# POOL asks for the rows of a tile, from tile 4 on, only when PE has transposed the tile three before

## The chip, the core and the metric

One core of a Trainium2 chip runs the whole program. The metric is device time in microseconds of one execution. Three runs of the kernel before took 96.12, 96.22 and 96.27 us; the median is 96.22.

## What is computed

A recommender head for 2,048 pairs of a user and an item. The pair's two embeddings of 32 values are joined, go through two layers of 128 with relu, and the head gives 1,250 probabilities. The head's input is the one-hot vector of the item beside the 128 hidden values, so that half of the head's product is just one column of its weights, picked by the item.

```
all_embed = concatenate([users_emb_w[users], items_emb_w[items]], axis=1)
h = relu(all_embed @ w1.T + b1)
h = relu(h @ w2.T + b2)
head_in = concatenate([one_hot(items, 1250), h], axis=1)
out = sigmoid(head_in @ w_head.T + b_head)
```

All is float32. The result has 2,048 x 1,250 values, 10.24 MB.

## The kernel before, in words

The 2,048 pairs are worked in 16 tiles of 128, one pair to a partition. The host lays an item's embedding and its column of the head side by side, 1,282 values, so that one indexed read of 5,128 bytes to a partition brings both. Every tile has its own place in the tile `rows`; nothing is used twice there, so gathers never wait for stores.

Five engines work in parallel, each through its own list of instructions, tied by semaphores:

- POOL (lines 162 to 180) asks for the gathers: for each tile first the item rows (line 173), then the user rows (line 177), both on the semaphore of that tile, `s_rows[t]`. From tile 4 on it waits until tile t-4 has landed (line 171). It has nothing else to do after the identity matrix.
- DVE splits a tile's 64 embedding values into a rounded part and the rest (`split_emb`, lines 213 to 220; it waits for `s_rows[t]`), copies the transposed result out of PSUM (`copy_embT`, line 224), takes the rest of the second hidden layer (`split_h2`, line 228), and adds the head's sums to the gathered column in place (`add_part`, line 241).
- PE transposes the split embedding (line 335, which raises `s_xT` by one for each tile), does layer 1 in two parts (lines 340 and 341), layer 2 (line 350), and four passes over the 1,250 columns of the head: bias, rounded h with rounded weights, rounded h with the rest of the weights, the rest of h with rounded weights (line 354, at the beginning and the end also lines 378 to 394). A number goes into the products as two parts, the rounded number and its rest.
- ACT does the first relu (line 293), the second one twice (lines 297 and 302) and the sigmoid in place (line 307).
- SP stores the finished parts of a tile (line 159), halves of 625 columns for most tiles.

The order is written out by hand. PE transposes ahead: in the body of tile t (lines 445 to 456, a loop that takes two tiles a round for tiles 2 to 13) come the bias pass, layer 1 of tile t+1, two passes, layer 2 of t+1, the transposition of t+2, the last pass. Tiles 0, 1, 14 and 15 are written out. So `s_xT` has the value t-2 when tiles 0 to t-3 have been transposed.

Of the kernel before, what the change touches and what calls it, by code (L numbers as in the profile page):

```python
# [6 lines left out]
BANK = 512  # L7
SLOTS = 2
IN_FLIGHT = 4
WARM = 3  # L10
WARM_SHORT = (4, 3)
HALVED = tuple(range(1, 14))
# [9 lines left out]
def rec_head_kernel(nc, pairs, user_rows, item_rows, w1T, b1, w2T, b2, w_hiddenT, b_head, out):  # L22
# [29 lines left out]
    assert B % P == 0 and H1 == P and H2 == P and 2 * K1 == P and item_rows.shape[1] == ITEM_ROW  # L52
    assert TILES > IN_FLIGHT and LAST % 2 == 1

# [6 lines left out]
    with ExitStack() as ctx:  # L61
# [6 lines left out]
        def sem(name):  # L68
            return ctx.enter_context(nc.semaphore(name))
# [54 lines left out]
        s_xT = sem("s_xT")  # L124
# [24 lines left out]
        @block.sync  # L149
        def _(sp):  # L150
            sp.dma_start(idx[:], pairs_v).then_inc(s_idx, 16)
            sp.dma_start(w_hid_f[:], w_hiddenT).then_inc(s_hidden, 16)
            for half in range(2):
                sp.dma_start(w1T_f[half * K1:(half + 1) * K1, :], w1T).then_inc(s_w1, 16)
            sp.dma_start(w2T_sb[:], w2T).then_inc(s_w2, 16)
            for t in range(TILES):
                for i, (c, n) in enumerate(stores[t][:-1] if t == LAST else stores[t]):
                    sp.wait_ge(s_prob, parts_until(t) if t in STORED_WHOLE else parts_until(t - 1) + i + 1)
                    sp.dma_start(out_v[:, t * N + c:t * N + c + n], logits(t, c, n)).then_inc(s_out, 16)
            sp.wait_ge(s_out, 16 * sum(len(s) for s in stores))  # L160

        @block.gpsimd
        def _(pool):
            pool.wait_ge(s_zero, 1)
            nc.gpsimd.affine_select(out=ident[:], in_=ident[:], compare_op=ALU.not_equal, fill=1.0, base=0,
                                    pattern=[[-1, P]], channel_multiplier=1).then_inc(s_ident, 1)
            pool.wait_ge(s_idx, 16)
            for t in range(TILES):

                if t >= IN_FLIGHT:  # L170
                    pool.wait_ge(s_rows[t - IN_FLIGHT], 32)
                at = t * ROW
                nc.gpsimd.indirect_dma_start(  # L173
                    out=rows[:, at + UD:at + ROW], out_offset=None, in_=item_rows,
                    in_offset=bass.IndirectOffsetOnAxis(ap=idx[:, 2 * t + 1:2 * t + 2], axis=0),
                ).then_inc(s_rows[t], 16)
                nc.gpsimd.indirect_dma_start(  # L177
                    out=rows[:, at:at + UD], out_offset=None, in_=user_rows,
                    in_offset=bass.IndirectOffsetOnAxis(ap=idx[:, 2 * t:2 * t + 1], axis=0),
                ).then_inc(s_rows[t], 16)  # L180
# [151 lines left out]
        def _(pe):  # L332
# [70 lines left out]
            def warm_up(count, cols):  # L403
                for _ in range(count):
                    nc.tensor.matmul(acc[0][:, 0:cols], warm_pe[:, 0:P], warm_pe[:, 0:cols], start=True, stop=True)  # L405

            pe.wait_ge(s_warm_pe, 1)
            warm_up(WARM, BANK)
            pe.wait_ge(s_ident, 1)
# [88 lines left out]
```

## Time and profile before

| | |
|---|---|
| median of three runs | 96.22 us |
| the profiled execution | 96.38 us |
| its span, from the first to the last instruction | 94.6 us |
| busy: PE, DVE, ACT, POOL | 60.0, 45.2, 41.6, 31.3 us |
| read from HBM, written to it | 11.56 MB, 10.24 MB |

The span is that of one profiled execution; the rest of the execution's time lies before its first and after its last instruction. A line such as L335 is a line of the kernel. PE's rows are matrix products, PEld's are weight loads beside them, and the ends of products are modelled. In the waits and in the chain, remote, or another core or an unknown queue, stands where a semaphore rose at a time at which none of the program's own instructions had just ended. The granted clock is given as a share of 2.4 GHz: 1.00, or 0.50 for 1.2 GHz. A DMA queue's share is the time of its packets against 16 engines over the stretch.

### The profile page before, as it was taken

To read this page: it belongs to the slowest core of one execution; us is meant where nothing else is said; L and a number is where in the kernel's file an instruction comes from. 1 tells how busy PE (TensorE), PEld (TensorE's weight loads), DVE (VectorE), ACT (ScalarE), POOL (GpSimd) and SP (SyncE) were. 2 spreads that over 40 slices of the span, in tenths; PEclk is the share of its full clock that TensorE was granted. 3 is DMA by queue.
4 is the path that set the end of the run, shared out by engine and by line. 5 is a ranking of instruction groups with operands and counts; after the bars stand their busy time and mean duration, and the time that the engine had idled before them with its cause. 6 is when DMAs were issued, how large, how long until landed. Compare 5 with 4: busy or idle time off the path is not lost.

```text
span 94.6 us, 991 instructions
## 1 busy us (share of the span) xinstructions
PE 60.0 (63%) x299; PEld 47.9 (51%) x299; DVE 45.2 (48%) x114; ACT 41.6 (44%) x92; POOL 31.3 (33%) x37
## 2 busy tenths in 40 slices
PE   3995962304004116000099999999999999999930
PEld 2443740203003014000088888888888888887820
DVE  5885530502000021000036388878788878787940
ACT  0975120003004000000224477877877977879860
POOL 2678777777777777772000000000000000000000
PEclk9999999955555555555555799999999999999998
DMA  2799899989989899988010346556556526657794
GB/s 28 257 268 263 267 259 263 280 256 254 352 282 275 259 383 332 290 267 265 13 49 0 135 175 230 213 209 271 235 195 242 195 81 271 271 222 306 285 364 178
DMA packets 8027, 21.84 MB, mean 231 GB/s; under 512 B 1236, under 2 KB 2134, under 8 KB 8024
## 3 DMA queue, kind: packets, MB, share of 16 engines
q0 software_dynamic: 2816, 10.77, 37.4%
q1 hardware_dynamic: 5056, 10.91, 30.6%
q10 hardware_dynamic: 152, 0.13, 0.4%
q8 instruction: 1, 0.02, 0.1%
q14 instruction: 2, 0.02, 0.1%
HBM read 11.56 MB, written 10.24 MB: 231 GB/s over the span
## 4 chain that ended last, share of the span: by engine, by line
PE 49%; another core or an unknown queue 33%; DMA 7%; ACT 4%; DVE 1%; issue 1%; POOL 1%
PE acc L354 33%; DMA rows<-user_rows,idx 5%; PE ps_h L350 4%; ACT rows L307 2%; PE ps_x L335 2%; DMA idx<-pairs 2%; PE ps_h L341 2%; PE ps_x L350 1%; POOL rows L173 1%; PE acc L384 1%; PE ps_h L340 1%; PE acc L394 1%; PE acc L388 1%; PE acc L378 1%
## 5 line engine op out<-in xcount | busy, mean ns | idle before, releaser
L241 DVE TENSOR_TENSOR rows<-acc,rows 128x625 f32<-128x625 f32 (+2 forms) x35 | 26.0, 749 | 8.7 <-remote 4.3
L307 ACT ACTIVATE rows<-rows 128x625 f32<-128x625 f32 (+2 forms) x35 | 23.5, 677 | 0.8 <-DVE rows L241 0.6
L293 ACT ACTIVATE h1T<-ps_h,b_sb 128x128 f32<-128x128 f32 x16 | 5.9, 368 | 31.6 <-remote 25.0
L224 DVE CAST embT<-ps_x 128x128 fp32r<-128x128 f32 x16 | 4.7, 292 | 31.4 <-PE ps_x L335 16.8
L173 POOL DMA_INDIRECT rows<-item_rows,idx x16 | 15.5, 968 | 5.9 <-issue 4.6
L177 POOL DMA_INDIRECT rows<-user_rows,idx x16 | 15.3, 955 | 4.9 <-issue 4.9
L350 PE MATMUL ps_h<-h1T,w2T_sb 128*128 128x128 f32 x30 | 7.0, 320 | 14.2 <-ACT h1T L293 14.2
L354 PE MATMUL acc<-w_hid_hi,h2T_hi 128*128 128x512 f32 (+1 forms) x39 | 11.3, 403 | 5.8 <-issue 5.8
L350 PEld LDWEIGHTS ps_h<-h1T,w2T_sb 128*128 128x128 f32 x30 | 5.1, 215 | 15.8 <-ACT h1T L293 15.2
L297 ACT ACTIVATE h2T_hi<-ps_h,b_sb 128x128 fp32r<-128x128 f32 x15 | 5.5, 367 | 13.4 <-PE ps_h L350 7.3
L354 PE MATMUL acc<-w_hid_hi,h2T_lo 128*128 128x512 f32 (+1 forms) x39 | 11.2, 398 | 0.0
L354 PE MATMUL acc<-bias_parts,bias_sel 128*128 128x512 f32 (+1 forms) x42 | 11.0, 371 | 0.0
L354 PE MATMUL acc<-w_hid_lo,h2T_hi 128*128 128x512 f32 (+1 forms) x39 | 10.7, 387 | 0.0
L354 PEld LDWEIGHTS acc<-w_hid_hi,h2T_hi 128*128 128x128 f32 x39 | 7.1, 211 | 6.8 <-issue 6.2
L340 PE MATMUL ps_h<-embT,w1T_hi 128*128 128x128 f32 x16 | 4.2, 262 | 6.9 <-issue 4.2
L405 PE MATMUL acc<-warm_pe 128*128 128x128 f32 (+1 forms) x26 | 7.5, 436 | 1.6 <-DVE warm_pe L185 1.6
L354 PEld LDWEIGHTS acc<-bias_parts,bias_sel 128*128 128x128 f32 x42 | 7.2, 199 | 1.3
L354 PEld LDWEIGHTS acc<-w_hid_lo,h2T_hi 128*128 128x128 f32 x39 | 7.1, 211 | 1.2
L340 PEld LDWEIGHTS ps_h<-embT,w1T_hi 128*128 128x128 f32 x16 | 3.2, 202 | 8.4 <-issue 4.7
L354 PEld LDWEIGHTS acc<-w_hid_hi,h2T_lo 128*128 128x128 f32 x39 | 6.8, 202 | 0.7
L405 PEld LDWEIGHTS acc<-warm_pe 128*128 128x128 f32 x26 | 4.3, 221 | 3.8 <-issue 2.1
L335 PE MATMUL ps_x<-ident,emb 128*128 128x128 f32 x16 | 4.7, 296 | 1.4 <-DVE emb L220 1.4
(44 smaller groups left out, 61.5 us busy)
## 6 DMA issues: line engine op xcount, KB each, us to landing
probs<-rows SPq DMA_DIRECT2D x20, 312.5 KB
probs<-rows SPq DMA_DIRECT2D x3, 625.0 KB
probs<-rows SPq DMA_DIRECT2D x6, 256.0 KB
w_hid_f<-w_hiddenT SPq DMA_DIRECT2D x1, 625.0 KB
rows<-item_rows,idx POOLq DMA_INDIRECT x16
rows<-user_rows,idx POOLq DMA_INDIRECT x16
probs<-rows SPq DMA_DIRECT2D x2, 113.0 KB
probs<-rows ACTq DMA_DIRECT2D x1, 113.0 KB
```

Of the source, the lines that this page charges most:

```text
L173: nc.gpsimd.indirect_dma_start(out=rows[:, at + UD:at + ROW], out_offset=None, in_=item_rows, in_offset=bass.IndirectOffsetOnAxis(ap=idx[: ...
L177: nc.gpsimd.indirect_dma_start(out=rows[:, at:at + UD], out_offset=None, in_=user_rows, in_offset=bass.IndirectOffsetOnAxis(ap=idx[:, 2 * ...
L224: nc.vector.tensor_copy(embT[:], ps_x[:, 0:P]).then_inc(s_embT, 1)
L241: nc.vector.tensor_tensor(logits(t, c, n), acc[t % SLOTS][:, c:c + n], logits(t, c, n), ALU.add).then_inc(s_sum, 1)
L293: nc.scalar.activation(h1T[:], ps_h[:, 0:P], ACT.Relu, bias=b12_sb[:, 0:1]).then_inc(s_h1, 1)
L297: nc.scalar.activation(h2T_hi[t % SLOTS][:], second_layer(t), ACT.Relu, bias=b12_sb[:, 1:2]).then_inc(s_h2_hi, 1)
L307: nc.scalar.activation(logits(t, c, n), logits(t, c, n), ACT.Sigmoid).then_inc(s_prob, 1)
L335: nc.tensor.transpose(ps_x[:, 0:P], emb[:], ident[:]).then_inc(s_xT, 1)
L340: nc.tensor.matmul(ps_h[:, 0:P], w1T_hi[:], embT[:], start=True, stop=False)
L350: nc.tensor.matmul(sums, w2T_sb[:], h1T[:], start=True, stop=True).then_inc(s_l2, 1)
L354: last = nc.tensor.matmul(acc[s][:, c:c + n], h, w[:, c:c + n], start=first, stop=end)
L405: nc.tensor.matmul(acc[0][:, 0:cols], warm_pe[:, 0:P], warm_pe[:, 0:cols], start=True, stop=True)
```

## The change

POOL gets one more wait ahead of a tile's two requests. From tile 4 on it waits until `s_xT` has reached t - 3 + 1, that is, until PE has transposed tiles 0 to t-3. Nothing else is touched.

```diff
--- before.py
+++ after.py
@@ -7,6 +7,7 @@
 BANK = 512
 SLOTS = 2
 IN_FLIGHT = 4
+AHEAD = 3
 WARM = 3
 WARM_SHORT = (4, 3)
 HALVED = tuple(range(1, 14))
@@ -169,6 +170,9 @@
 
                 if t >= IN_FLIGHT:
                     pool.wait_ge(s_rows[t - IN_FLIGHT], 32)
+                if t >= AHEAD + 1:
+
+                    pool.wait_ge(s_xT, t - AHEAD + 1)
                 at = t * ROW
                 nc.gpsimd.indirect_dma_start(
                     out=rows[:, at + UD:at + ROW], out_offset=None, in_=item_rows,
```

## Rows read from the trace of the kernel before

**Rows 1.** The page, its header.
```profile
span 94.6 us, 991 instructions
```

**Rows 2.** The page: chain that ended last, by engine.
```profile
PE 49%; another core or an unknown queue 33%; DMA 7%; ACT 4%; DVE 1%; issue 1%; POOL 1%
```

**Rows 3.** Waits: who, for what, us in total, times, longest.
```profile
ACT h1T L293 <- remote: 25.0, 2, 16.4
...
DVE embT L224 <- remote: 14.6, 2, 11.2
```

**Rows 4.** Timeline of PE, DVE, ACT: start, us, what, idle before.
```profile
9.68 0.33 PE L335 MATMUL ps_x<-ident,emb 128*128 128x128 f32 x1 [1.38 <-DVE emb L220]
...
10.04 0.29 DVE L224 CAST embT<-ps_x 128x128 fp32r<-128x128 f32 x1 [0.42 <-PE ps_x L335]
...
13.90 0.28 PE L335 MATMUL ps_x<-ident,emb 128*128 128x128 f32 x1
...
17.18 0.29 DVE L224 CAST embT<-ps_x 128x128 fp32r<-128x128 f32 x1 [3.33 <-remote]
...
23.35 0.41 PE L335 MATMUL ps_x<-ident,emb 128*128 128x128 f32 x1
...
34.77 0.29 DVE L224 CAST embT<-ps_x 128x128 fp32r<-128x128 f32 x1 [11.22 <-remote]
...
35.45 0.41 PE L341 MATMUL ps_h<-embT,w1T_lo 128*128 128x128 f32 x1
...
46.67 0.37 ACT L293 ACTIVATE h1T<-ps_h,b_sb 128x128 f32<-128x128 f32 x1 [16.35 <-remote]
```

**Rows 5.** Stretches: PE, PEld, DVE, ACT, POOL busy (x), granted clock, DMA share, GB/s.
```profile
8.00:11.00 3.00, 1.62 (x13) 1.40 (x12) 1.62 (x5) 0.37 (x3) 2.08 (x4) 1.00 0.87 247
...
18.00:45.00 27.00, 4.88 (x15) 3.16 (x14) 2.72 (x9) 2.03 (x5) 18.97 (x21) 0.52 0.92 290
...
45.00:46.00 1.00, 0.00 (x0) 0.00 (x0) 0.00 (x0) 0.00 (x0) 0.00 (x0) 0.50 0.03 6
...
48.00:53.00 5.00, 5.00 (x17) 4.23 (x17) 2.35 (x6) 1.61 (x4) 0.00 (x0) 0.50 0.18 68
...
53.00:85.00 32.00, 32.00 (x192) 28.09 (x191) 26.07 (x67) 24.86 (x57) 0.00 (x0) 1.00 0.54 209
...
84.00:86.00 2.00, 2.00 (x14) 1.58 (x12) 1.53 (x3) 1.57 (x5) 0.00 (x0) 1.00 0.98 395
```

**Rows 6.** Timeline of POOL: first request of tiles 0, 4 and 15.
```profile
2.84 1.09 POOL L173 DMA_INDIRECT rows<-item_rows,idx  x1 [1.31 <-DMA idx<-pairs]
...
13.39 0.94 POOL L173 DMA_INDIRECT rows<-item_rows,idx  x1 [0.30 <-issue]
...
40.87 0.94 POOL L173 DMA_INDIRECT rows<-item_rows,idx  x1 [0.30 <-issue]
```

**Rows 7.** Chain that ended last, pieces in time: start, us, what.
```profile
4.24 4.49 DMA rows<-user_rows,idx
...
47.88 0.21 PE ps_x L335
...
53.20 0.11 PE ps_x L335
...
84.59 0.11 PE ps_x L335
```

**Rows 8.** Timeline of DVE: split of tile 5.
```profile
54.84 0.18 DVE L218 CAST emb<-rows 128x64 fp32r<-128x64 f32 x1
```

**Rows 9.** DMA queues: whole span; 53 to 85; 24 to 26. Packets, MB, share.
```profile
q0 software_dynamic: 2816, 10.77, 37.4%
...
q1 hardware_dynamic: 2598, 6.66, 53.4%
...
q0 software_dynamic: 131, 0.44, 66.4%
q1 hardware_dynamic: 144, 0.26, 34.0%
```

## The prediction

> **What bounds the kernel now.** I read the header first: the span is 94.6 us [rows 1]. The profiled execution as a whole took 96.38 us, so 1.8 us lie around its span; it is 0.16 us above the median of 96.22. Then the chain of work that ended last, by engine [rows 2]: PE holds 49% of the span, but 33%, some 31 us, stand under a name that is no engine of this program. The reader is to see there that a third of the time is neither work nor a wait for an engine that was still busy. The waits tell who stood still [rows 3]: ACT waited 25.0 us before the first relu and DVE 14.6 us before it copied the transposed embedding, each twice, released by something called remote. Both wait there for a result of PE.
>
> The timeline shows what remote means [rows 4]. At the start PE's transposition (line 335) is over at 9.68 + 0.33 = 10.01, and DVE copies its result at 10.04: PE's word is heard at once. The next transposition starts at 13.90, is booked as over at 14.18, and DVE copies at 17.18, 3.0 us later. The third is over at 23.76 and copied at 34.77, 11.0 us late. The second half of layer 1 of tile 2 (line 341) is over at 35.86, and ACT takes it at 46.67, 10.8 us late. So PE's results come late, and ever later. (The ends of matmuls are modelled; whether the matmul itself or only its word was late is the same for those who wait.)
>
> The stretches say when this stops [rows 5]. From 18 to 45 the DMA engines are 0.92 busy and PE works 4.88 of 27 us; from 45 to 46 the DMA falls to 0.03; ACT goes on at 46.67. From 48 to 53 PE is busy throughout at a granted clock of 0.50 (the lower level, 1.2 GHz, after a stretch with PE mostly idle), and from 53 to 85 throughout at 1.00 (2.4 GHz). From 84 to 86 the DMA engines are 0.98 busy, with stores alone, and PE loses nothing; so it is not DMA traffic as such. What runs from 4 to 45 and not afterwards is the gathers. POOL asks for them without a pause [rows 6]: tile 0 at 2.84, tile 4 at 13.39, tile 15 at 40.87, which is (40.87 - 13.39)/11 = 2.50 us a tile. Against this stands 8 to 11 [rows 5], where the DMA is 0.87 busy with gathers and the transposition of 10.01 was still heard at once: a gather in flight alone does not make PE late, a long unbroken run of them does. The kernel is thus nearly two programs in a row: 45 us of gathers, then 48 us of compute and stores.
>
> **The change part by part.** Twelve waits are added on POOL, for tiles 4 to 15. Each is satisfied when the transposition of tile t-3 has been signalled. Behind the waiting instruction on POOL lie only the two requests of tile t and the later tiles; POOL has no other work by then, so the wait holds up gathers and nothing else. Who waits for these: DVE's split of tile t (lines 214 to 220), then PE's transposition of t. The waits themselves I cost at nothing: POOL needs 2.50 us a tile and PE's tile takes longer, (84.59 - 53.20)/11 = 2.85 us [rows 7]. Nothing is removed; SP's queue with its 31 stores is passed by nothing, but its stores will now run beside gathers, and the sum must hold that.
>
> 1. Up to tile 3 nothing changes. Tile 4 is asked for when the second transposition is heard, 17.2 as before [rows 4] (14.2 if PE is late no more: 3.0 us to the good, kept for the range; tile 4 is no longer in flight at 15, which speaks for some of it), instead of 13.39.
>
> 2. Do rows arrive in time? A tile lands 4.1 us (40.87 to about 45, where the DMA ends in [rows 5]) to 5.9 us after its request (2.84 to 8.73, the end of the wait at 4.24 + 4.49 in [rows 7], beside the weights). It is needed when DVE splits it, at 54.84 for tile 5 [rows 8], 1.2 us before that tile's place for the transposition in the chain (53.20 + 2.85 = 56.05). With three periods of 2.85 from request to transposition there are 7.3 us. So the latency is covered; beside stores the throughput decides.
>
> 3. The period p of a tile while gathers are on. Lower bound: PE's 2.85 us. Upper bound: gathers and stores take the DMA engines one after the other. All gathers take 37.4% of 94.6 us [rows 9], 35.4 us, 2.21 us a tile. Stores take 53.4% of 32 us for 6.66 MB [rows 9], so 1.64 us for a tile's 0.64 MB. Together 3.85 us. The trace of before has no long stretch with both, so neither end is shown. Where one store met the gathers, from 24 to 26, their shares were 66.4% and 34.0% [rows 9], full engines and no loss; but a packet's time also holds its waits, which overlap with those of other packets, so 3.85 is too much. I take the middle, 3.35.
>
> 4. The clock. PE will still idle between the second and third transposition, so I keep one tile at the lower clock: 53.20 - 47.88 = 5.32 instead of 2.85 [rows 7], 2.5 us.
>
> 5. The sum. Eleven periods lead from the transposition of tile 1 to that of tile 12, which asks for tile 15; three more tiles at 2.85 (8.6) follow, then the end after the last transposition as before, 94.55 - 84.59 = 10.0. Span = 17.2 + 2.5 + 11p + 8.6 + 10.0 = 38.3 + 11p. With p = 3.35: 75.2; with the 1.8 around it **77.0 us**. With p = 2.85: 71.5; with 3.85: 82.5. Taking off the 3.0 of step 1 gives 68.5 as the lowest. Are stores left over at the end? Gathers and stores fill 35.4 + 16 x 1.64 = 61.6 us of DMA in all, which fits between 2.84 and 75, so I add no tail.
>
> **The rivals.**
>
> *PE alone sets the pace.* Stores don't hold up rows: they fall behind, and catch up in the last three tiles and the tail, where no gather is left. Then p is 2.85 and the time 71.5 us (68.5 to 73). For it: from 24 to 26 the rows kept two thirds of the engines. Against it: 2.21 us of rows in a period of 2.85 leave 0.64 us a tile for stores of 1.64, and PE loses nothing to late signals in this case, which the trace of before shows nowhere beside gathers after 14 us. The Trainium skill, DMA: Bandwidth & Descriptors, section on queues, rings and completion order, says that each DMA engine goes round the queues that have work, one packet at a time. By that rule rows never wait behind a backlog of stores, and this rival would be the forecast; the shares of 24 to 26 agree with it, for one store.
>
> *PE is held in part.* Gathers that come with gaps still hold PE for some of each period, so p lies between 3.85 and 5.1. For it: PE was late already at 14.2, after only ten microseconds of gathers. Against it: it was not late at 10.0. With p = 4.5: 38.3 + 49.5 + 1.8 = 89.6 us. Faster still than before.
>
> *A loop that starves itself: slower.* The brake listens to just the signal that gathers make late. If PE stands still for as long as any gather is moved and runs only between, a period is the 2.50 of POOL's tile plus PE's 2.85, 5.35 us, and the time 38.3 + 58.9 + 1.8 = 99.0. If it is held from request to landing, 4.1 + 2.85 = 6.95 and 116.6. If PE's clock stays at its lower level because of the gaps, a tile takes 5.32 and the time is 98.6. The point from which it decides is p = (94.6 - 38.3)/11 = 5.12 us. For it: from 18 to 45 PE got 4.88 of 27 us. Against it: 8 to 11, where gathers and prompt signals went together, and the fact that a gather which waits lets the DMA go quiet, so that lateness cannot grow from tile to tile as it did.
>
> *The late signals do not come from the gathers.* Then they stay at 17.2, 34.8 and 48.1 for tiles 1 to 3 [rows 4, 7]; tile 5 is asked for at 34.8 and needed at 54.84, tile 6 at 48.1 and needed 2.85 later than tile 5, at 57.7; from there on 7.3 us stand against 4.1 to 5.9: nothing moves, 96.4 us. For it: stores at 0.98 of the DMA leave PE alone. Against it: the lateness ends within 2 us of the last gather. The Trainium skill, SBUF — State Buffer, section on its two separate sides, says that engines and DMA reach the memory by different ports and that PE never waits for anyone. By that rule gathers could not hold PE and this rival would be the forecast; the trace speaks against it with a lateness of 11 us that goes when they go.
>
> **How the numbers follow.** The three runs lie within 0.15 us, so about 0.2% can be told from no change. The forecast with its own range of 73 to 82.5 gets 0.42, PE alone 0.17 (68.5 to 73), PE held in part 0.17 (82.5 to 96), no effect 0.04 (96.4), the loop 0.20 (97 to 117). Faster is 0.42 + 0.17 + 0.17 = 0.76, same 0.04, slower 0.20. The range runs from the lowest bound, 68.5, over the first four cases to where the loop begins, 97.0; left out is the loop, 0.20.
>
> **What would show it.** Right: POOL idle before its line 173 from tile 4 on, released by PE's line 335; gathers spread to about 55 us or later; the share of the unknown name in the chain down from 33% to under 10%; PE's digits without the hole from 14 to 46; transpositions 2.9 to 3.9 us apart, with the granted clock at 1.00 from about 25 us on; DMA busy over 0.8 in the middle. Step 2 is wrong if DVE's split waits for rows. Step 3 is wrong if transpositions come closer than 2.85 or further apart than 3.85 us. Step 4 is wrong if the lower clock lasts for more than a tile or two. The forecast falls if remote waits of several us stand before ACT's line 293 and DVE's line 224 in each tile (the loop), or if they stay where they were with POOL waiting (no effect).

## The result, and the profile after

The changed kernel takes 71.10 us (median of ten runs, 70.43 to 73.07); beside them the kernel before took 96.01 (94.90 to 96.41). The ratio is 0.739, with a 95% interval of 0.735 to 0.743. The ratios here and below are those of the faster executions alone; of the changed kernel's, the slower took 72.0 to 73.1 us at a mean granted clock of 0.94 to 0.97, the faster 70.4 to 71.2 at 0.97 to 1.00. The profiled execution took 70.38 us. The forecast was 77.0 with a range of 68.5 to 97.0: the side and the range held, but the time came out 5.9 us below the forecast and below the forecast's own 73 to 82.5, in the range of the rival that gave 71.5 (68.5 to 73).

From line 173 of before on, the lines stand four further down: POOL's requests are now lines 177 and 181, DVE's copy 228, ACT's relus 297 and 301, PE's transposition 339, layer 1 344 and 345, layer 2 354, the head 358.

The page of the changed kernel (header, the granted clock and the DMA share in 40 slices of 1.71 us, two DMA queues, the chain by engine):

```profile
span 68.3 us, 1003 instructions
...
PEclk9999999998569999999999999999999999999998
DMA  0699798874799989999999999999999998968883
...
q0 software_dynamic: 2816, 10.77, 46.7%
q1 hardware_dynamic: 5056, 10.91, 42.3%
...
PE 69%; DMA 9%; ACT 6%; issue 4%; another core or an unknown queue 3%; DVE 3%; POOL 2%
```

The unknown share of the chain is down from 33% [rows 2] to 3%, and PE's is up from 49 to 69%. The DMA engines are 0.8 busy or more from slice 12 to slice 35: gathers and stores now share the time that they had one after the other. Only three slices show less than the full clock.

The waits (who, for what, us in total, times, longest):

```profile
POOL rows L177 <- PE ps_x L339: 9.8, 9, 1.9
ACT h1T L297 <- PE ps_h L345: 8.2, 10, 3.1
ACT h2T_hi L301 <- PE ps_h L354: 6.8, 11, 1.3
DVE embT L228 <- PE ps_x L339: 5.5, 7, 2.4
...
DVE embT L228 <- remote: 1.9, 1, 1.9
```

The 25.0 and 14.6 us of remote waits [rows 3] are one wait of 1.9 us. In their place POOL waits, which costs nothing by itself: it waits for PE, as the change asks.

The timeline of the changed kernel, PE's transpositions and those who take up its results (start, us, what, idle before):

```profile
12.48 0.27 PE L339 MATMUL ps_x<-ident,emb 128*128 128x128 f32 x1
...
14.35 0.29 DVE L228 CAST embT<-ps_x 128x128 fp32r<-128x128 f32 x1 [1.91 <-remote]
...
16.02 0.27 PE L339 MATMUL ps_x<-ident,emb 128*128 128x128 f32 x1
...
16.33 0.29 DVE L228 CAST embT<-ps_x 128x128 fp32r<-128x128 f32 x1
...
25.50 0.27 PE L339 MATMUL ps_x<-ident,emb 128*128 128x128 f32 x1
...
26.83 0.37 ACT L301 ACTIVATE h2T_hi<-ps_h,b_sb 128x128 fp32r<-128x128 f32 x1 [1.27 <-PE ps_h L354]
...
26.86 0.29 DVE L228 CAST embT<-ps_x 128x128 fp32r<-128x128 f32 x1 [0.96 <-PE ps_x L339]
...
34.95 0.37 ACT L297 ACTIVATE h1T<-ps_h,b_sb 128x128 f32<-128x128 f32 x1 [1.35 <-PE ps_h L345]
...
45.32 0.20 DVE L222 CAST emb<-rows 128x64 fp32r<-128x64 f32 x1 [1.17 <-DMA rows<-user_rows,idx]
```

Tile 1 is heard 1.6 us late (12.75 to 14.35) instead of 3.0 [rows 4]; tile 2 at once, where before it was 11.0 us late. Later PE is still late now and then, by about 1.1 us (a transposition, 25.77 to 26.86; layer 1 of tile 7, over at 33.87 and taken up at 34.95), and once the rows are (45.32, tile 11).

POOL's item requests (its timeline):

```profile
10.95 0.94 POOL L177 DMA_INDIRECT rows<-item_rows,idx  x1 [0.30 <-issue]
...
15.10 0.94 POOL L177 DMA_INDIRECT rows<-item_rows,idx  x1 [1.84 <-remote]
...
17.59 0.95 POOL L177 DMA_INDIRECT rows<-item_rows,idx  x1 [0.30 <-issue]
...
20.85 0.94 POOL L177 DMA_INDIRECT rows<-item_rows,idx  x1 [1.05 <-PE ps_x L339]
...
37.33 0.94 POOL L177 DMA_INDIRECT rows<-item_rows,idx  x1 [1.90 <-PE ps_x L339]
...
49.88 0.94 POOL L177 DMA_INDIRECT rows<-item_rows,idx  x1 [0.74 <-PE ps_x L339]
```

The last tile is asked for at 49.88 instead of 40.87 [rows 6]. Between two tiles POOL now mostly stands still for 0.5 to 1.9 us. The runs below show that such pauses, without listening to PE, give most of the effect.

Stretches (PE, PEld, DVE, ACT, POOL busy, granted clock, DMA share, GB/s):

```profile
13.00:18.00 5.00, 3.52 (x16) 2.50 (x16) 3.03 (x10) 2.03 (x5) 2.55 (x4) 0.85 0.59 152
18.00:22.00 4.00, 4.00 (x20) 3.54 (x20) 1.59 (x6) 1.74 (x6) 2.43 (x3) 0.76 1.00 363
...
26.00:58.00 32.00, 29.50 (x169) 24.58 (x168) 23.33 (x60) 22.33 (x50) 15.11 (x17) 1.00 1.01 387
```

and the pieces of the chain for the transpositions of tiles 4, 12 and 15 (start, us):

```profile
22.81 0.11 PE ps_x L339
...
48.99 0.11 PE ps_x L339
...
58.26 0.11 PE ps_x L339
```

Tile 4 to tile 15 took (58.26 - 22.81)/11 = 3.22 us a tile, with the clock at 1.00 and the DMA full. Single tiles are 2.86 to 4.06 us apart.

### The profile page after: what moved, and what is told of

Same layout as the page of the kernel before. It is cut to its first block, busy times and chain, and to the rows that moved or that the text cites. A ratio compares the mean times of both kernels' runs of the same rounds, so it can differ in the third digit from the quotient of the medians.

```text
span 68.3 us, 1003 instructions
## 1 busy us (share of the span) xinstructions
PE 58.3 (85%) x299; PEld 45.8 (67%) x299; DVE 45.3 (66%) x114; ACT 41.6 (61%) x92; POOL 31.4 (46%) x37
## 4 chain that ended last, share of the span: by engine, by line
PE 69%; DMA 9%; ACT 6%; issue 4%; another core or an unknown queue 3%; DVE 3%; POOL 2%
PE acc L358 44%; PE ps_h L354 9%; DMA rows<-user_rows,idx 6%; PE ps_x L339 3%; PE ps_h L344 3%; PE ps_h L345 3%; DMA idx<-pairs 3%; ACT h2T_hi L301 2%; ACT rows L311 2%; POOL rows L177 2%; PE acc L388 2%; PE acc L398 2%; PE acc L382 2%; PE acc L392 2%
## 5 line engine op out<-in xcount | busy, mean ns | idle before, releaser
L358 PE MATMUL acc<-w_hid_hi,h2T_hi 128*128 128x512 f32 (+1 forms) x39 | 10.8, 386 | 0.2 <-ACT h2T_hi L301 0.2
L358 PE MATMUL acc<-w_hid_hi,h2T_lo 128*128 128x512 f32 (+1 forms) x39 | 10.7, 382 | 0.0
L358 PE MATMUL acc<-w_hid_lo,h2T_hi 128*128 128x512 f32 (+1 forms) x39 | 10.2, 372 | 0.0
L354 PE MATMUL ps_h<-h1T,w2T_sb 128*128 128x128 f32 x30 | 6.4, 297 | 0.3 <-issue 0.3
```

Source lines behind the costliest of these rows:

```text
L354: nc.tensor.matmul(sums, w2T_sb[:], h1T[:], start=True, stop=True).then_inc(s_l2, 1)
L358: last = nc.tensor.matmul(acc[s][:, c:c + n], h, w[:, c:c + n], start=first, stop=end)
```

## The experiments

The theory of the prediction was that a long unbroken run of gathers makes PE late. What in a gather does it was open: its bytes and DMA traffic, POOL being at work, or the indexed requests as such. And it was open what the brake, the added wait, gives: that POOL listens to PE, or just that it pauses. In every run below, late means the time from the end of a transposition to DVE's copy of it.

**Fewer bytes (on the kernel before).** An item's gathered row is cut from 1,282 to 282 values; DVE adds a fixed tile in place of the gathered column, so the choice by item is left out of the head.

```diff
-                    out=rows[:, at + UD:at + ROW], out_offset=None, in_=item_rows,
+                    out=rows[:, at + UD:at + UD + GOT], out_offset=None, in_=item_rows,
-                nc.vector.tensor_tensor(logits(t, c, n), acc[t % SLOTS][:, c:c + n], logits(t, c, n),
+                nc.vector.tensor_tensor(logits(t, c, n), acc[t % SLOTS][:, c:c + n], w_hid_f[:, c:c + n],
```

> The kernel before, without the brake, in which a gather brings 282 of the 1,282 values of an item's row (1,128 instead of 5,128 bytes a partition), and DVE adds a fixed tile in place of the gathered column; POOL makes as many requests as before. Theory of the traffic: it is the bytes of an unbroken run of gathers that make PE's results late; with a fifth of them nothing is late, transpositions follow at 2.85 us from the start, time 64 to 70 us. Rival, POOL's requests: they make PE late whatever they move; then the remote waits of 8 to 16 us stay until POOL is done near 45 us, time 90 to 96 us.

It took 95.69 us; the kernel before, on the same chip, 94.41. Waits and the stretch of the gathers:

```profile
DVE embT L225 <- remote: 21.5, 2, 19.5
ACT h1T L294 <- remote: 18.0, 2, 12.9
```

```profile
18.00:45.00 27.00, 7.53 (x21) 5.28 (x21) 2.11 (x6) 2.67 (x7) 19.09 (x21) 0.50 0.32 86
```

The DMA engines are 0.32 busy, not 0.92 [rows 5], and PE is late all the same: by 1.6, 6.8 and 9.1 us for tiles 1 to 3. Bytes and DMA load are not the cause.

**As many bytes, without POOL.** SP loads plain blocks of 128 rows, two tiles in flight; POOL asks for nothing. The choice by index is left out.

```diff
+                if t >= 2:
+                    sp.wait_ge(s_rows[t - 2], 32)
+                at, u = t * ROW, (t % 9) * P
+                sp.dma_start(rows[:, at + UD:at + ROW], item_rows[u:u + P, :]).then_inc(s_rows[t], 16)
+                sp.dma_start(rows[:, at:at + UD], user_rows[u:u + P, :]).then_inc(s_rows[t], 16)
```

> The kernel before, in which SP loads 128 rows in a block for each tile (the choice by index is left out), two tiles in flight, and POOL asks for nothing. As many bytes reach the same places, unbroken. Theory of the traffic: PE is late as before while the loads run, some 30 to 35 us, time 78 to 90 us. Rival, POOL's requests: PE is never late, transpositions at 2.85 us, time 64 to 72 us.

77.92 us. Nothing is late by more than 0.3 us, and the same stretch of loads reads:

```profile
18.00:40.00 22.00, 21.91 (x130) 18.92 (x129) 17.92 (x47) 16.66 (x37) 0.00 (x0) 1.00 0.85 261
```

PE is busy throughout at 0.85 of the DMA. The time stays at 78 because SP's stores queue behind its loads: the last transposition is at 51.9, the end at 75.9. So PE is late through POOL's requests, not through what they move.

**One tile in flight (on the kernel before).** POOL waits for the landing of each tile before it asks for the next.

```diff
-IN_FLIGHT = 4
+IN_FLIGHT = 1
```

> The kernel before with one tile in flight instead of four: a brake that listens to landings and not to PE. A tile is asked for when the last has landed, some 4.2 us after its own request, so that the DMA goes quiet for 1 to 2 us in each tile. Theory that gaps in the run are enough: no waits above 2 us on PE, the gathers set the pace, 2.8 + 15 x 4.2 + 4.1 + 11 = 81, time 78 to 85 us. Rival, that the brake must follow PE: PE is late in each tile by several us, time 92 us or more.

115.96 us, a miss in size. Nothing is late by over 0.3 us, but a tile takes some 6.3 us from request to request, and 63% of the chain is DMA:

```profile
DMA 63%; POOL 13%; issue 12%; PE 6%; POOLq 1%; DVE 1%; ACT 1%
```

Pauses cure the lateness; a brake that waits for the landing pays the whole latency in every tile.

**No stores in the middle (on the changed kernel).** The stores of tiles 2 to 13 are left out.

```diff
+                if 2 <= t <= 13:
+                    continue
```

> The changed kernel without the stores of tiles 2 to 13. In the changed kernel a period is 3.2 us from tile 4 to tile 15. If the 0.35 us above PE's 2.85 come from stores that share the DMA engines, the period falls to 2.85 and the time to 65 to 67 us. If they come from gathers that make PE late, the period stays at 3.1 to 3.2 and the time at 69 to 71 us.

70.41 us, nothing gained. A tile takes (58.0 - 22.3)/11 = 3.25 us, much as with the stores, and PE is late by 1.0 to 1.4 us in every second tile:

```profile
28.91 0.27 PE L341 MATMUL ps_x<-ident,emb 128*128 128x128 f32 x1
...
30.14 0.37 ACT L303 ACTIVATE h2T_hi<-ps_h,b_sb 128x128 fp32r<-128x128 f32 x1 [1.48 <-PE ps_h L356]
...
30.18 0.29 DVE L230 CAST embT<-ps_x 128x128 fp32r<-128x128 f32 x1 [0.85 <-PE ps_x L341]
```

The 0.40 us a tile above PE's 2.85 are PE's lateness here: behind tile 4 no split waits for rows. In the changed kernel three long gaps stand behind a late result of PE and one behind rows. So leaving out the stores took away that one wait and brought two more late results; that the two periods agree so closely may be chance. Stores do make rows slower, by 2.0 us (the item rows' median from issue to landing):

```profile
rows<-item_rows,idx POOLq DMA_INDIRECT x16, 4.4
```

The changed kernel has 6.4 in its place:

```profile
rows<-item_rows,idx POOLq DMA_INDIRECT x16, 6.4
rows<-user_rows,idx POOLq DMA_INDIRECT x16, 6.1
```

**POOL busy with something else.** The run with SP's blocks, and 32 memsets of 128x1024 on POOL.

```diff
+            for k in range(32):
+                nc.gpsimd.memset(busy[:], 0.0).then_inc(s_busy, 1)
+                pool.wait_ge(s_busy, k + 1)
```

> As the run with blocks loaded by SP (77.9 us, nothing late), but POOL fills a tile of 128 x 1,024 values 32 times in a row meanwhile, and asks for no transfer. Theory that PE is late because of POOL's requests for transfers: nothing is late, time 76 to 80 us. Rival, that a busy POOL of any kind makes PE late: waits of several us for PE's results while POOL works, time 84 us or more.

78.02 us against the 77.92 of its base (from another chip); nothing is late by over 0.3 us, with POOL at work from 2.5 to 35.4. POOL's being busy is not the cause.

**POOL asks for plain blocks (on the kernel before).** The requests stay on POOL, without an index; the choice is left out.

```diff
+                pool.dma_start(rows[:, at + UD:at + ROW], item_rows[u:u + P, :]).then_inc(s_rows[t], 16)
+                pool.dma_start(rows[:, at:at + UD], user_rows[u:u + P, :]).then_inc(s_rows[t], 16)
```

> The kernel before, in which POOL asks for the 16 tiles as plain blocks of 128 rows (the choice by index is left out), two requests a tile, unbraked. Theory that any request made by POOL counts: PE is late as in the kernel before until POOL is done, time 88 to 97 us. Rival, that only requests with an index do it: nothing late, time 66 to 80 us.

63.56 us; nothing late. Such a request takes POOL 0.54 us where an indexed one takes 0.94 [rows 6], so the landing of tile t-4 becomes the brake, with pauses of 0.6 to 2.6 us. Because of these pauses the run does not decide between its two theories.

**Half the indexed requests (on the kernel before).** User rows come in blocks from SP, so the choice of the user is left out; POOL's 16 item requests stay indexed.

```diff
+                sp.dma_start(rows[:, at:at + UD], user_rows[u:u + P, :]).then_inc(s_user[t], 16)
...
-                    pool.wait_ge(s_rows[t - IN_FLIGHT], 32)
+                    pool.wait_ge(s_rows[t - IN_FLIGHT], 16)
```

> The kernel before, unbraked, with POOL's 16 requests for the item rows alone; the user rows are loaded by SP in blocks (their choice by index is left out). POOL asks once for each tile, its pace is set by the landing of the tile four before. Theory that PE is late as long as POOL asks without a pause: the lateness ends with POOL's last request, between 25 and 38 us, time 78 to 90 us. Rival, that it takes the second, small request of each tile: nothing late, time 66 to 75 us.

64.20 us; nothing late, where the expectation had PE late up to POOL's last request; it came out as under its rival, that the second, small request of each tile does it (66 to 75 us). Its stretch from 4 to 35 has PE at work and the DMA full:

```profile
4.00:35.00 31.00, 30.39 (x166) 24.08 (x165) 23.15 (x61) 20.11 (x47) 14.56 (x15) 1.00 1.02 385
```

Here too the landing brakes POOL, with 0.75 to 2.5 us between requests. So indexed requests with such pauses leave PE alone even with the DMA full. Because of these pauses the run can't decide for the rival or against it, and no run has item requests alone without a pause. With both requests in each tile, pauses are enough (one tile in flight, above, and the long pause, below). So what is left is the unbroken run; whether it needs both kinds of request stays open.

**Does PE stand still, or only its word? (on the kernel before)** Forty products that nobody needs, 80 records, go in ahead of the transposition of tile 2.

```diff
+            for _ in range(40):
+                nc.tensor.matmul(ps_x[:, 2 * P:3 * P], warm_pe[:, 0:P], warm_pe[:, 0:P], start=True, stop=True)
```

> The kernel before, with 40 products of 128 x 128 that nobody needs put between the last pass of tile 0 and the transposition of tile 2, where PE's results are 11 us late. If PE computes on time and only its word is late, their starts follow one another at 0.1 to 0.3 us as in the warm-up. If PE itself stands still, their starts show holes of 1 us or more, or the 40 take more than 20 us.

103.37 us, against 96.06 of before on the same chip. PE's timeline (a line with x31 puts 31 records together):

```profile
22.67 4.89 PE L438 MATMUL ps_x<-warm_pe 128*128 128x128 f32 x31
29.23 0.27 PE L438 MATMUL ps_x<-warm_pe 128*128 128x128 f32 x1 [1.67 <-issue]
31.36 0.27 PE L438 MATMUL ps_x<-warm_pe 128*128 128x128 f32 x1 [1.86 <-issue]
...
43.96 0.37 PE L438 MATMUL ps_x<-warm_pe 128*128 128x128 f32 x1 [2.43 <-issue]
...
48.16 6.73 PE L438 MATMUL ps_x<-warm_pe 128*128 128x128 f32 x40 [1.02 <-issue]
```

The first 31 records start close together, then one every 1.4 to 2.8 us, though they wait for nobody; from 48.16, some 5 us after POOL's last request (42.03 + 0.94), the other 40 run off in 6.73 us. So PE itself stands still, and not only its word is late. The holes outlast the requests, and the traffic too: from 45 to 48 the DMA engines are 0.01 busy. Whether the first 31 ran when they are booked isn't shown; the transposition at 23.35 is booked as prompt in the same way, and its result was heard 11.0 us late [rows 4].

**A pause without listening (on the kernel before).** POOL does a memset of a spare tile behind each tile's two requests, 128x384 (short) or 128x1024 (long). The short one:

```diff
+                nc.gpsimd.memset(busy[:], 0.0).then_inc(s_busy, 1)
+                pool.wait_ge(s_busy, t + 1)
```

> The kernel before, with a memset of a spare 128x384 tile on POOL behind each tile's two requests, and no wait for PE. POOL then asks for a tile every 2.9 to 3.0 us instead of 2.50 (the 128x1024 memset took 1.03 us). If an unbroken run of POOL's indexed requests is what makes PE stand, and any pause between two tiles' requests lifts that, nothing is late by over 1 us, the last tile is asked for at about 47, is transposed at about 54, and the time is 64 to 68 us, below the changed kernel's 71.1. If only pauses as long as those in the changed kernel (1.0 to 1.9 us) lift it, lateness grows as before and the time is 85 to 97. If what helps is that POOL listens to PE, so that PE can fall no further behind, it is over 85 as well.

> As the run with the short memset, with 128x1024 values: a tile is asked for every 3.5 to 3.6 us and the last one at about 56. If pauses are what helps, PE is prompt throughout and waits for rows instead: 3.5 us a tile, the time 73 to 77 us. If the listening helps and not the pause, lateness of several us stays and the time is over 85. Between the two runs: the long one better than the short one means that the length of the pause decides; the short one better means that any pause does.

Short: 83.06 us (81.40 to 84.62), ratio 0.860 (0.841 to 0.878). Long: 76.82 us (76.56 to 77.28), ratio 0.809 (0.798 to 0.820). The short memset takes 0.43 us and a tile is asked for every 2.90; in the profiled execution (84.62 us) PE is late by 3.3, 1.5 and 2.4 us for tiles 5 to 7 and prompt from 50 on, when POOL has asked for everything (48.22 + 0.94). The waits with the short pause:

```profile
DVE embT L228 <- remote: 11.2, 3, 3.7
ACT h1T L297 <- remote: 8.1, 3, 3.1
ACT h2T_hi L301 <- remote: 8.0, 3, 3.4
```

The long memset takes 0.97 us, a tile is asked for every 3.44, and no transposition is late by more than 0.3; now DVE waits for rows instead:

```profile
ACT h1T L297 <- PE ps_h L345: 12.6, 14, 3.2
DVE emb L222 <- DMA rows<-user_rows,idx: 8.2, 5, 3.2
```

Most of the 25 us can be had without listening to PE. The expectation for the short pause, 64 to 68 or over 85, missed on both sides: a pause works by its length. What listening seems to add is the length: POOL pauses just as long as PE needs, 71.1 against 76.8 and 83.1. No run has a fixed pause that gives the 3.2 us a tile of the changed kernel, so whether listening beats a pause of the right length is not shown.

**The distance (on the changed kernel).**

```diff
-AHEAD = 3
+AHEAD = 4
```

> The changed kernel with AHEAD 4: POOL asks for tile t when tile t-4 has been transposed. In steady state the pauses are the same, one tile per transposition; at the start one more tile is asked for without a pause. By the theory of pauses the period stays 3.1 to 3.3 us and the start loses 0 to 3 us: 70 to 75 us. If distance itself mattered (rows in time), it would be a little faster, 68 to 71.

74.66 us (74.43 to 75.11), ratio 0.784 (0.774 to 0.794). From tile 3 to tile 15 the transpositions are (62.4 - 24.0)/12 = 3.20 us apart, as in the changed kernel ((58.4 - 20.1)/12 = 3.19). Of the 5.0 us by which the span is longer (73.3 against 68.3), 4.0 lie ahead of that: five tiles are asked for in one run, tiles 1 and 2 are heard 2.3 and 1.3 us late, and tile 3 is transposed at 24.0 instead of 20.1. The other 1.0 lies behind the last transposition.

```diff
-AHEAD = 3
+AHEAD = 2
```

> The changed kernel with AHEAD 2: POOL asks for tile t, from tile 3 on, when tile t-2 has been transposed. The pauses are longer and begin a tile earlier, so PE should be prompt; but from request to need there are 2 x 2.85 - 1.2 = 4.5 us against a landing in 4.1 to 6.3, so DVE's split waits for rows and a period is 3.0 to 3.8 us: 70 to 79 us. If lateness rather than rows sets the 0.35 us above 2.85 in the changed kernel, and rows land in 4.1, it could reach 66 to 69.

86.31 us (86.12 to 89.46), ratio 0.906 (0.889 to 0.923); the profiled execution took 88.94. No transposition is late by more than 0.3, and DVE waits for rows:

```profile
POOL rows L177 <- PE ps_x L339: 28.6, 10, 4.3
DVE emb L222 <- DMA rows<-user_rows,idx: 22.8, 12, 4.0
```

A tile takes (75.5 - 20.7)/12 = 4.57 us, more than the 3.0 to 3.8 expected. From tile 3 on, 6.0 to 8.3 us pass between a tile's first request and its split, where the sum had a landing in 4.1 to 6.3: tile 12 is asked for at 54.19 and split at 62.03. And POOL's request begins 0.8 us after the transposition that it waits for (53.40 to 54.19), which the sum had at nothing. Three is the best of the distances tried. No run with the whole computation beats the changed kernel; the two near 64 us, which leave a choice by index out, show what is still to be had at a period of 2.87 us.

## Why the prediction held, and where it was off

The reading of the trace of before held in its main point: PE is late beside an unbroken run of gathers, and gaps lift that. The runs add that POOL's requests do it and not the bytes, and that short gaps lift it only in part. The rival in which the late signals have another cause fell with the result. The loop that starves itself would have needed PE to stand still for each request, pauses or not; in the run with half the indexed requests, with pauses of 0.75 us and more between them, nothing is late by over 0.3 us.

**Step 1** took 17.2 us for tile 1; it was heard at 14.35, 2.85 us to the good. The prediction named this gain and kept it for the range. The distances point the same way: tile 1 is heard at 13.23 with three tiles in the first unbroken run (distance 2), at 15.70 with five, and at 17.18 without a brake [rows 4]. But these are single executions, and the same start differs between runs: with four tiles 14.35, and 14.30 without the middle stores; without a brake 17.18, and 15.80 in the run with forty products. By these starts, as an estimate, 1.5 to 2.9 us are the brake's.

**Step 2** failed for one tile by the sign that it gave itself: DVE's split of tile 11 waited 1.2 us for rows (45.32), 8.0 us after its request at 37.33. The landing was put at 4.1 to 5.9 us, against 7.3 of slack. In the changed kernel the item rows take a median of 6.4 us and the user rows, asked for 1.25 us later, 6.1, so a tile is complete some 7.35 us after its first request, an estimate from the two medians. The slack was too large as well: POOL's request begins 0.8 us after the transposition that it waits for (49.10 to 49.88 for tile 15), which the step put at nothing. The other tiles were covered because a tile took 3.22 us and not 2.85: 3 x 3.22 - 1.2 - 0.8 = 7.7.

**Step 3** had nearly the right size for the wrong reason, which was luck. The period from tile 4 to 12 was (48.99 - 22.81)/8 = 3.27 us, forecast 3.35. But what stands above 2.85 is in the main PE still being late in some tiles, not gathers and stores taking the DMA one after the other: without the middle stores the period stays at 3.25. Of the four gaps above 3.0 us between tiles 4 and 15, three stand behind a late result of PE (the transposition of tile 5 by 1.1 us, layer 1 of tile 7 by 1.1, the transposition of tile 13 by 0.8), one behind the rows of tile 11. The longest, 4.06 us, is beyond the 3.85 that the step named as its bound. PE's lateness is the mechanism of the rival "PE is held in part", at a fraction of its size. The Trainium skill, DMA: Bandwidth & Descriptors, section on queues, rings and completion order, says that a DMA engine goes round the queues that have work; by that rule rows are not held behind a backlog of stores, and the runs agree in the main: with the stores the landing is 2.0 us longer and one tile waits 1.2 us for its rows, and the period is 3.22 us with them and 3.25 without the middle ones.

**Step 4** charged a whole tile at the lower clock. The stretches show 0.85 and 0.76 from 13 to 22, so only part of the work ran at the lower level. From tile 1's word to the transposition of tile 4 the chain took 22.81 - 14.35 = 8.46 us where the sum had 2.5 + 3 x 3.35 = 12.55. How the 4.1 us divide between the clock and three periods at PE's own pace was not separated.

**Step 5**, the sum: -2.85 at the start, -4.1 up to tile 4, 8 x (3.27 - 3.35) = -0.6 up to tile 12, 9.27 instead of 8.6 for the last three tiles, 10.0 after the last transposition as forecast (68.3 - 58.26), 2.1 instead of 1.8 around the span. Together -6.6: 77.0 becomes 70.4, the profiled execution's time.

That the time lies in the range of the rival "PE alone sets the pace" is a coincidence: that rival wanted a period of 2.85 and the late start, and got neither.

## What to carry to other kernels

A third of the span under the name of an unknown queue, and results that are heard long after their instruction is booked as over, call for a look at what else is issued at that time; here it was POOL's back-to-back indexed requests, and neither a busy DMA nor a busy POOL. Hold such requests back to the pace at which the rows are used, and tie the brake to the consumer's progress, at the shortest distance that covers the landing beside the stores: two tiles starve, four lengthen the first unbroken run. A brake that waits for each landing, and the longer of the two fixed pauses tried, cure the lateness too and cost more; the shorter cures it in part.

## What the runs showed of the hardware

- PE stands still while POOL asks without a pause, and for up to some 5 us after (42.97 to 48.16 in the run with forty products). How long one result is late follows the pace of the requests: a tile every 2.50 us, up to 11.0 us late [rows 4]; every 2.90, up to 3.3; every 3.44, 0.3 at most. The number of tiles in flight does not tell these apart. As an estimate, a landing in 4.1 to 5.9 us at 2.50 us a tile makes 1.6 to 2.4 tiles in the kernel before. With the long pause, where the item and user rows' medians are 6.5 and 6.0 us, a landing in 1.25 + 6.0 us at 3.44 makes 2.1. By what path POOL's requests hold PE stays open: the runs exclude bytes, DMA load, stores and other work on POOL, and no view shows what PE waits for. Whether indexed requests differ from plain ones in anything but their length (0.94 and 0.54 us) stays open as well, since the plain ones ran with pauses.
- The Trainium skill, SBUF — State Buffer, section on its two separate sides, says that PE never waits for anyone at the memory's ports. No run here shows a port; what they show is that PE was 9.1 us late through another engine's requests at a DMA share of 0.32, so whoever plans by that sentence alone would have forecast no effect here.
- The holes between PE's records open only after 31 of them (4.9 us in the run with forty products). Whether those 31 ran when they are booked isn't shown, so the trace may show a stall many instructions after the one at which it began.
